# The next chunk's x and B/C products prepared inside a chunk's pass, and the gated output written over its gate

### What is the reference?

```python
# L = 2048 tokens, D_MODEL = 1024, H = 64 heads of P = 64, state N = 128, G = 8 groups, K = 4 taps
proj = jnp.einsum('bld,pd->blp', hidden_states, in_proj_w)
gate, hbc, dt = proj[..., :I], proj[..., I:I + CONV_DIM], proj[..., -H:]
conv = conv_bias
for k in range(K):
    conv = conv + pad[:, k:k + L, :] * conv_weight[:, k]
xBC = jax.nn.silu(conv)          # split into x, Bm, Cm
dt_p = jax.nn.softplus(dt + dt_bias)
dA = jnp.exp(dt_p * -jnp.exp(A_log))
dtx = dt_p[..., None] * x
def step(state, inp):
    dA_t, dtx_t, B_t, C_t = inp
    state = state * dA_t[..., None, None] + dtx_t[..., None] * B_t[:, :, None, :]
    return (state, jnp.einsum('bhpn,bhn->bhp', state, C_t))
y = scan(step) + x * D
yn = y * rsqrt(mean(y * y over its group) + EPS) * norm_weight * silu(gate)
out = jnp.einsum('bli,di->bld', yn, out_proj_w)
x = x + out + ffn(xn)            # xn = layernorm(x)
```

### What was edited?

Each engine's instructions for the next chunk's x (`x_transposes`, `x_out`, `times_dt`) move from the start of a pass into the pass before. TensorE's B transposes and C-B products (`chunk_products`) and ScalarE's copy of B (`b_out`) move to the end of the pass before; on TensorE they stand ahead of `fill(3)`. The gated output is written over `sg[:, c]`, no longer over `xs`, so the next gate waits for `z_split`. The low half of C for the next half moves up within the last pass.

```diff
@@ -720,7 +720,7 @@
                     nc.scalar.activation(raw[:, q % 2, TAPS - 1:], p_proj[q % 2][:], ACT.Copy,
                                          scale=1.0 / SCALE).then_inc(proj_evac, 1)
                 else:
-                    at_least(act, z_done, NC * (v - 1) + q - NCT + 1)
+                    at_least(act, z_split, NC * (v - 1) + q - NCT + 1)
                     nc.scalar.activation(sg[:, q - NCT, :], p_proj[q % 2][:], ACT.Copy,
                                          scale=1.0 / SCALE).then_inc(proj_evac, 1)
 
@@ -751,6 +751,18 @@
                 at_least(act, inter_done, k)
                 nc.scalar.activation(st16[:, 0, :], src, ACT.Copy).then_inc(st_high, 1)
 
+            def x_out(k):
+
+                act.wait_ge(xtr_done, k + 1)
+                at_least(act, ydx_done, k)
+                nc.scalar.activation(xs[:], p_x[:], ACT.Copy).then_inc(xs_ready, 1)
+
+            def b_out(k):
+
+                act.wait_ge(misc_done, k + 1)
+                at_least(act, snew_done, k)
+                nc.scalar.activation(bs16[:], p_bs, ACT.Copy).then_inc(misc_evac, 1)
+
             def decay_exps(k, s, c, b):
 
                 act.wait_ge(dec_done, 2 * k + b + 1)
@@ -790,8 +802,10 @@
             state_high(0, state_in[:])
             for q in (NCT, NCT + 1):
                 gate_silu(0, q)
+            x_out(0)
             act.wait_ge(rec_full[0], 16)
             decay_exps(0, 0, 0, 0)
+            b_out(0)
 
             def body(j, last):
                 for s in range(2):
@@ -801,12 +815,6 @@
                         k = 8 * j + NC * s + c
                         units = lambda place: units_done(c, place) if ahead else []
                         silus = lambda which: which.get(c, []) if ahead else []
-                        act.wait_ge(xtr_done, k + 1)
-                        at_least(act, z_split, k)
-                        nc.scalar.activation(xs[:], p_x[:], ACT.Copy).then_inc(xs_ready, 1)
-                        act.wait_ge(misc_done, k + 1)
-                        at_least(act, snew_done, k)
-                        nc.scalar.activation(bs16[:], p_bs, ACT.Copy).then_inc(misc_evac, 1)
                         act.wait_ge(dtx_done, k + 1)
                         at_least(act, intra_done, k)
                         nc.scalar.activation(dx16[:, 0, :], dtx[:], ACT.Copy).then_inc(dx_high, 1)
@@ -834,6 +842,8 @@
                                 state_high(k + 1, state_in[:])
                             else:
                                 state_high(k + 1, state[:])
+                        if c < NC - 1 or ahead:
+                            x_out(k + 1)
                         for q in units(2):
                             unit_out(v + 1, q, k)
                         act.wait_ge(y_done, k + 1)
@@ -841,7 +851,7 @@
 
                         nc.scalar.activation(z16[:, 1, :], y[:], ACT.Square, accum_out=sumsq[:, c % 2:c % 2 + 1]).then_inc(sq_done, 1)
                         act.wait_ge(z_done, k + 1)
-                        nc.scalar.activation(z16[:, 0, :], xs[:], ACT.Copy).then_inc(z_high, 1)
+                        nc.scalar.activation(z16[:, 0, :], sg[:, c, :], ACT.Copy).then_inc(z_high, 1)
                         weights_high(j, s, c, 1, last)
                         for q in silus(SILU_END):
                             silu(v + 1, (s + 1) % 2, q)
@@ -851,6 +861,7 @@
                             act.wait_ge(rec_full[1 - s], 16 * (j + 1) if s == 0 else 16 * (j + 2))
                         if c < NC - 1 or ahead:
                             decay_exps(k + 1, s if c < NC - 1 else 1 - s, (c + 1) % NC, 0)
+                            b_out(k + 1)
                         for q in units(3):
                             unit_out(v + 1, q, k)
 
@@ -949,6 +960,13 @@
                 nc.vector.scalar_tensor_tensor(o, p_out[:], rstd[:, c % 2:c % 2 + 1], o, op0=ALU.mult,
                                                op1=ALU.add).then_inc(acc_done, 1)
 
+            def times_dt(k, s, c):
+
+                dve.wait_ge(xs_ready, k + 1)
+                at_least(dve, wx_split, k)
+                nc.vector.tensor_tensor(heads(dtx[:]), heads(xs[:]), per_head(record(s, A_DT, c)),
+                                        ALU.mult).then_inc(dtx_done, 1)
+
             group_constants(0)
             for q in range(NU):
                 for n in (2 * q + RING, 2 * q + RING + 1):
@@ -959,6 +977,8 @@
                 if XT + 1 <= q <= XT + 2:
                     bc_low(0, 0, q - 1)
             state_low(0, state_in[:])
+            dve.wait_ge(rec_full[0], 16)
+            times_dt(0, 0, 0)
 
             def body(j, last):
                 for s in range(2):
@@ -969,14 +989,8 @@
                         k = 8 * j + NC * s + c
                         first = isinstance(k, int) and k == 0
                         ps_, pc = ((s, c - 1) if c else (1 - s, NC - 1))
-                        if c == 0:
-                            dve.wait_ge(rec_full[s], 16 * (j + 1))
-                            if s == 1 and ahead:
-                                group_constants(j + 1)
-                        dve.wait_ge(xs_ready, k + 1)
-                        at_least(dve, wx_split, k)
-                        nc.vector.tensor_tensor(heads(dtx[:]), heads(xs[:]), per_head(record(s, A_DT, c)),
-                                                ALU.mult).then_inc(dtx_done, 1)
+                        if c == 0 and s == 1 and ahead:
+                            group_constants(j + 1)
                         dve.wait_ge(dx_high, k + 1)
                         nc.vector.tensor_tensor(dx16[:, 1, :], dtx[:], dx16[:, 0, :], ALU.subtract).then_inc(dx_split, 1)
                         dve.wait_ge(inter_done, k + 1)
@@ -1018,6 +1032,12 @@
                         if not (last and s == 1 and c == NC - 1):
                             dve.wait_ge(st_done, k + 1)
                             state_low(k + 1, state_in[:] if (s == 1 and c == NC - 1) else state[:])
+                        if c < NC - 1:
+                            times_dt(k + 1, s, c + 1)
+                        elif ahead:
+                            bc_low(v + 1, (s + 1) % 2, XT + 1)
+                            dve.wait_ge(rec_full[1 - s], 16 * (j + 1) if s == 0 else 16 * (j + 2))
+                            times_dt(k + 1, 1 - s, 0)
                         dve.wait_ge(intra_done, k + 1)
                         dve.wait_ge(ydx_done, k + 1)
                         nc.vector.tensor_tensor(y[:], y[:], p_y[:], ALU.add).then_inc(y_done, 1)
@@ -1026,20 +1046,20 @@
                         elif c == 2:
                             dve.wait_ge(sg_ready, NC * v + NC)
                         dve.wait_ge(y_done, k + 1)
-                        nc.vector.scalar_tensor_tensor(xs[:], y[:], SCALE, sg[:, c, :], op0=ALU.mult,
+                        nc.vector.scalar_tensor_tensor(sg[:, c, :], y[:], SCALE, sg[:, c, :], op0=ALU.mult,
                                                        op1=ALU.mult).then_inc(z_done, 1)
                         dve.wait_ge(sq_done, k + 1)
                         at_least(dve, rstd_done, k - 1)
                         nc.vector.tensor_scalar(var[:, c % 2:c % 2 + 1], sumsq[:, c % 2:c % 2 + 1], OUT_POW2 / GC,
                                                 EPS * OUT_POW2, ALU.mult, ALU.add).then_inc(var_done, 1)
                         dve.wait_ge(z_high, k + 1)
-                        nc.vector.tensor_tensor(z16[:, 1, :], xs[:], z16[:, 0, :], ALU.subtract).then_inc(z_split, 1)
+                        nc.vector.tensor_tensor(z16[:, 1, :], sg[:, c, :], z16[:, 0, :], ALU.subtract).then_inc(z_split, 1)
                         for q in units_done(c, 0) + units_done(c, 1) + units_done(c, 2) if ahead else []:
                             if q < NCT:
                                 convolve(nj, ns, q)
                         weights_low(j, s, c, 1, last)
-                        if ahead and c >= 2:
-                            bc_low(v + 1, (s + 1) % 2, XT + c - 2)
+                        if ahead and c == 2:
+                            bc_low(v + 1, (s + 1) % 2, XT)
 
             steps(dve, body)
             zt_out(STEPS * 8 - 1)
@@ -1091,10 +1111,34 @@
                         last = nc.tensor.transpose(p_zT[:, x, i, :], z16[:, x, i * P:(i + 1) * P], ident16[:])
                 last.then_inc(ztr_done, 1)
 
+            def x_transposes(k, v, s, c):
+
+                if c == 0:
+                    pe.wait_ge(silu_done, NCT * v + XT)
+                at_least(pe, zt_evac, k - 1)
+                for i in range(XT):
+                    last = nc.tensor.transpose(p_x[:, i * P:(i + 1) * P], xT[:, s, i, c * P:(c + 1) * P], ident32[:])
+                last.then_inc(xtr_done, 1)
+
+            def chunk_products(k, v, s, c, ahead=True):
+
+                t = slice(c * P, (c + 1) * P)
+                if c == 0:
+                    pe.wait_ge(bc_split, 2 * (v + 1))
```

(39 more changed lines are left out.)

### Where does the old version spend its time?

The page is one execution under the profiler, slowest core; times in us unless marked ns, Lnnn a source line. Parts: engine busy times, 40 slices in busy tenths (PEclk is TensorE's granted clock), DMA queues, the critical chain, the costliest instruction groups (busy, mean ns, idle before and its releaser), DMA issues.

```text
span 3358.6 us, 56267 instructions
## 1 busy us (share of the span) xinstructions
PE 3187.0 (95%) x19484; PEld 1582.4 (47%) x19484; DVE 2531.6 (75%) x4158; ACT 1901.1 (57%) x3481; POOL 341.2 (10%) x406
## 2 busy tenths in 40 slices
PE   6997999999999999999999899999999999999996
PEld 3553444444444444444444444444444444444443
DVE  5665687878788787878788687878788787878775
ACT  2102566656566565656666465656566565656663
POOL 0000001101011010101111001101011010101101
PEclk8998999999999999999999999999999999999997
DMA  4423111102010111101013211102010111102001
GB/s 154 163 70 137 48 49 49 49 25 68 31 45 31 50 49 50 49 32 61 31 70 107 99 49 50 49 25 68 31 45 31 50 49 50 49 26 67 31 7 54
DMA packets 55248, 188.96 MB, mean 56 GB/s; under 512 B 6400, under 2 KB 10624, under 8 KB 54272
## 3 DMA queue, kind: packets, MB, share of 16 engines
q1 hardware_dynamic: 54912, 184.72, 16.1%
HBM read 153.57 MB, written 31.13 MB: 55 GB/s over the span
## 4 chain that ended last, share of the span: by engine, by line
PE 53%; DVE 17%; issue 11%; ACT 8%; DVEq 1%; DMA 0%; ACTq 0%; POOL 0%; SPq 0%; POOLq 0%
PE m_ps L1054 49%; DVE m_conv L923 4%; DVE W_hl L888 3%; ACT m_dec L761 2%; ACT W_hl L710 2%; DVE m_dec L990 2%; DVE m_y L1023 1%; DVE m_dtx L978 1%; PE m_ps L1109 1%; DVE m_conv L919 1%; DVE m_xs L1029 1%; PE m_ps L1091 1%; ACT m_z L844 1%; DVE m_wx L993 1%; PE m_ps L1105 1%
## 5 line engine op out<-in xcount | busy, mean ns | idle before, releaser
L1054 PE MATMUL m_ps<-xn_hl,W_hl 128*128 128x512 f16 x4608 | 1053.4, 381 | 15.5 <-PEq L80 15.5
L1054 PE MATMUL m_ps<-W_hl,m_zT 128*128 128x512 f16 x3072 | 714.6, 383 | 17.3 <-DVE m_zT L941 15.1
L1054 PE MATMUL m_ps<-W_hl,xn_hl 128*128 128x512 f16 x3072 | 694.2, 379 | 0.0
L1054 PEld LDWEIGHTS m_ps<-xn_hl,W_hl 128*128 128x128 f16 x4608 | 440.1, 98 | 513.5 <-issue 26.1
L1054 PEld LDWEIGHTS m_ps<-W_hl,m_zT 128*128 128x128 f16 x3072 | 299.4, 99 | 393.2 <-DVE m_zT L941 24.3
L1054 PEld LDWEIGHTS m_ps<-W_hl,xn_hl 128*128 128x128 f16 x3072 | 292.8, 98 | 339.7
L923 DVE SCALAR_TENSOR_TENSOR m_conv<-m_raw,m_cwg,m_conv 128x512 f32<-128x512 f32 x576 | 433.0, 752 | 22.1
L949 DVE SCALAR_TENSOR_TENSOR m_acc<-m_ps,m_norms,m_acc 128x512 f32<-128x512 f32 x256 | 191.4, 748 | 249.0 <-PE m_ps L1054 248.8
L761 ACT ACTIVATE m_dec<-m_ps,m_rec 128x128 f32<-128x128 f32 x1024 | 291.0, 366 | 32.0 <-PE m_ps L1109 30.5
L842 ACT ACTIVATE m_z<-m_y 128x512 f16<-128x512 f32 x128 | 80.7, 630 | 345.1 <-DVE m_y L1023 345.1
L871 POOL TENSOR_TENSOR m_dtx<-m_dtx,m_rec 128x512 f32<-128x512 f32 x128 | 133.6, 1043 | 1108.7 <-DVE m_dx L981 1108.7
(11 more groups left out here) (140 smaller groups left out, 4092.2 us busy)
## 6 DMA issues: line engine op xcount, KB each, us to landing
stage_w<-in_w_proj SPq DMA_DIRECT2D x160, 512.0 KB, 3.6
stage_w<-in_w_out SPq DMA_DIRECT2D x64, 512.0 KB, 4.9
p_xrow<-in_x SPq DMA_DIRECT2D x16, 512.0 KB, 4.5
part_scratch<-p_orow SPq DMA_DIRECT2D x16, 512.0 KB, 2.9
m_acc<-part_scratch SPq DMA_DIRECT2D x4, 2048.0 KB, 9.1
out<-m_acc SPq DMA_DIRECT2D x4, 2048.0 KB, 6.7
stage_w<-in_w_base SPq DMA_DIRECT2D x8, 512.0 KB, 4.4
xn_scratch<-xn_hl SPq DMA_DIRECT2D x2, 2048.0 KB, 11.2
```

Source lines behind the costliest of these rows:

```text
L1054: last = nc.tensor.matmul(out, lhs(a), rhs(b), start=first and n == 0, stop=stop and n == 2)
```

### How long did it take before?

| what | value |
|---|---|
| median of the timed runs | 3360.16 us |
| span of the profiled execution | 3358.6 us |
| TensorE matmul busy | 3187.0 us (95%) |
| VectorE busy | 2531.6 us (75%) |
| ScalarE busy | 1901.1 us (57%) |
| GpSimd busy | 341.2 us (10%) |
| TensorE in the chain that ended last | 53% |
| "issue" in the same chain | 11% |

### What was predicted before the run?

The prediction took TensorE to bound the main loop. It summed 3360 + 143 (decays stalls) + 26 (low half of C) - 70 (old waits) = 3459 us, settling at 3450 us, between 3405 and 3490.

### Did it help?

New time over old: 1.0565, so slower.

The changed kernel takes 3550.9 us (median of four, 3548.87 to 3551.68), against 3359.2 us for the kernel before in the same comparison. The ratio is 1.0565 (95% interval 1.0549 to 1.058): 5.6% slower, and above the top of the predicted range. The profiled execution of the changed kernel has a span of 3548.7 us, 190.1 us more than before.

The account below looks back on a forecast made before the run.

Parts of the forecast that it names:

- The main cause: Before a group's last chunk, B and C products wait for ScalarE's decays copy, no longer covered by the fill: 143 us.
- The step that failed: Stalls before a group's last chunk, counted as idle time only: 16 of 5.40 us and 15 of 3.80 us.
- The low half of C: In a group's last pass, products wait for VectorE's low half of C: 0.8 us, 31 times, 26 us at most.
- The gain: Chain at a pass's start moved into the pass before, copy of B asked for later: at most 69.5 us gained.
- both old waits: TensorE's waits for the low half of the weighted x (39.5 us) and ScalarE's copy of B (30.0 us), both removed.
- The case for a faster kernel: If ScalarE copied decays earlier: stalls about 1.5 us, some 47 us, both old waits gone: 3338 us; chance of faster 0.08.

### Why was the prediction right on the direction and wrong on the size?

The forecast was 3450 us (3405 to 3490), slower with a chance of 0.89. The kernel took 3550.9 us, slower by 5.6% where 2.7% was forecast.

**The main cause, foreseen.** The changed kernel makes the B and C products of the next chunk ahead of the last fill of projection matmuls. Before the last chunk of each group of four (a half) these products need ScalarE's copy of the transposed decays, which comes late in ScalarE's stream. TensorE stood still 31 times for it, 157.3 us in all. With the products put back behind the fill for this one chunk the kernel took 3345.7 us; with ScalarE's copy moved ahead instead it took 3345.7 us too, both about 0.5% faster than before. With nothing but this wait put into the kernel before, it took 3553.9 us, against the 3362.7 us of that kernel beside it.

The Trainium skill says in "Trainium Architecture — The Big Picture" (Inside one NeuronCore) that the engines run their own instruction streams in parallel and "synchronize only through semaphores". This case agrees: the copy lasts 0.26 us, and its place behind other work made a stall of 6.05 us of it.

**The step that failed: a stall was priced at its own length.** The prediction counted the idle time and took the matmuls' speed as given. Behind the stalls the granted clock stood at 0.50 of full speed (1.2 instead of 2.4 GHz). Behind one of them, read closely, it stayed there for some 5.5 us of work, with a weight load every 0.43 us, against 0.21 us at full clock. With the stalls filled by dummy matmuls the clock behind that place was 1.00, and the kernel took 3485.7 us, 65 us less than the changed kernel, with 671 matmuls more; that time lies inside the predicted 3405 to 3490 us. That is the price of the lowered clock: about 2.1 us for each of 31 stalls, on top of some 5 us of idle. Against the kernel before, TensorE's busy time rose by a little less, 58.2 us, as that kernel lost some time to the same clock. That loss is a gain that the prediction left out as well: with the products put back, TensorE was busy 11.1 us less than before, and the waits for ScalarE's copy of B, behind six of which the clock was low in the kernel before, are gone there. No run shows how much of the 11.1 us is the clock.

The Trainium skill describes this in "TensorE: Matmul & The Clock Gate" (What's actually happening): "the default state is throttled, and activity releases the throttle", with 1.2 GHz when idle and 2.4 GHz when busy. The trace agrees with both levels, by its 0.50 and 1.00; by that page alone a long stall costs more than its length.

**The stalls were longer than read from the trace before.** I took 5.40 and 3.80 us, 143 us in all; they lasted 6.05 and 4.16 us, 157.3 us, 14 us more. With only the wait put into the kernel before they lasted 5.45 and mostly 3.83 us, close to what was read. The change itself put VectorE's scaling of the next x (0.68 us) ahead of the sum that ScalarE's square waits for, so the copy of the decays came later still. The prediction used the old distance between the engines. It also counted 16 long stalls and 15 short ones, and there were 15 and 16, as ScalarE splits no weights there in the last step; that is worth 1.6 us.

**The low half of C: right.** Forecast at most 26 us, measured 25.0 us in 31 waits of 0.81 us.

**The gain: mis-sized.** The prediction took off both old waits, 69.5 us. The one for the copy of B (30.0 us) did go. The one for the low half of the weighted x fell from 39.5 only to 10.4 us, and with the products put back, where no stall gives VectorE time to catch up, to 20.3 us. The prediction put this wait down to the chain at the start of the pass (transpose, copy, scale). In the pass read closely, VectorE comes to the low half behind two weight halves of 3.00 us together and a product of 1.21 us, and in the kernel before it came to it 2.19 us after the high half was there: its own order set the wait. This is part of why the rest of the change, free of the stall, brings 0.4 to 0.5% and not the 1.3% of the two old waits less 26 us. With the products put back, 20.3 us of this wait and 11.5 us of the one for the decays' copy are left and two smaller waits grew by 8.2 us, against 11.1 us less matmul time.

**The case for a faster kernel.** The prediction made it 3338 us, with stalls of about 1.5 us and both old waits gone. That sum left out the 26 us for the low half of C; with them it is 3364 us.

**The sum.** From the 3459 us of the terms to 3551 us: 58 us more matmul time, which the clock explains, 14 us for the longer stalls, 10 us of gain that did not come, and 7.5 us in two smaller waits that grew (for the exponentials and for the transposed output), less 1 us for the low half of C: 89 of 92 us. The other 9 us are my rounding down to 3450.

### What carries over to other kernels?

When an instruction is moved ahead of independent work on the busiest engine, look up every semaphore that it waits for and where the engine that gives it stands at that moment; work that used to cover the wait is now behind it. Price a stall of several us on TensorE at its length plus the matmuls behind it at half the clock (here 5 us and 2.1 us), unless other work fills it. Moving a short copy forward in the other engine's stream can be the cheaper cure: here 0.26 us of ScalarE's work moved turned 5.6% slower into 0.5% faster.

### What did the runs show that I had not expected?

Adding 671 useless matmuls in the stalls of the changed kernel made it 65 us faster (3550.9 to 3485.7 us).

How long TensorE stood idle did not alone decide whether the clock fell. In the kernel before it stood twelve times 2.04 to 3.21 us for the copy of B at the start of a half. Behind six of them the clock was lowered (0.50 to 0.63 over the next 3 us), behind six it was 1.00, the longest among them. Two of the twelve, in the timeline of that kernel (start us, us, instruction, [idle before]):

```profile
923.57 1.46 PE L1054 MATMUL m_ps<-m_st,m_bc 128*128 128x512 f16 x3 [2.61 <-ACT m_bs L809]
...
1675.58 0.82 PE L1054 MATMUL m_ps<-m_st,m_bc 128*128 128x512 f16 x3 [3.21 <-ACT m_bs L809]
```

And the granted clock in the 3 us behind each:

```profile
923.57:926.57 3.00, 3.00 (x14) 1.62 (x15) 2.24 (x4) 1.72 (x6) 1.14 (x2) 0.50 0.00 0
...
1675.58:1678.58 3.00, 3.00 (x20) 1.63 (x21) 2.30 (x5) 1.73 (x6) 1.14 (x2) 1.00 0.00 0
```

After 2.61 us of idle three matmuls took 1.46 us, after 3.21 us they took 0.82 us. What else decides it was not tried. All 31 stalls of the changed kernel, of 4.16 or 6.05 us, were followed by a lowered clock (0.50 to 0.78 over the next 6 us), and with the stalls filled to 0.4 us the gate's matmuls behind them took 379 ns in the mean, as in the kernel before.
